# Causal attention on one core: where the probabilities above the diagonal become 0, and when P times V runs

**Profiler page.** One profiled execution on the slowest core, in us unless ns is written; L12 is line 12 of the kernel. 1 busy time (PEld: TensorE's weight loads), 2 busy tenths in 40 slices (PEclk: granted clock), 3 DMA queues, 4 the chain that ended last, 5 costly groups with the idle time before them and its releaser, 6 DMA issues.

```text
span 2810.9 us, 71698 instructions
## 1 busy us (share of the span) xinstructions
PE 2580.5 (92%) x24589; PEld 1617.6 (58%) x24589; DVE 2181.7 (78%) x4487; ACT 1923.0 (68%) x4985; POOL 1609.7 (57%) x1968
## 2 busy tenths in 40 slices
PE   5889888866887699999999999999999999999998
PEld 2333333322322376777777777777777777777774
DVE  3777787546999688888888888888888888888883
ACT  1466666755665477777777777777777777777775
POOL 0000000006777587777777777777777777777771
PEclk6799999977999899999999999999999999999999
DMA  4000102003433221122222222122212222222211
GB/s 151 1 14 14 27 14 53 18 0 110 130 127 128 71 57 51 51 70 56 57 56 71 61 57 55 50 80 56 55 51 70 56 57 56 71 61 57 54 49 30
DMA packets 175272, 165.30 MB, mean 59 GB/s; under 512 B 42486, under 2 KB 149812, under 8 KB 174788
## 3 DMA queue, kind: packets, MB, share of 16 engines
q1 hardware_dynamic: 174916, 160.72, 20.3%
HBM read 63.03 MB, written 8.65 MB: 26 GB/s over the span
## 4 chain that ended last, share of the span: by engine, by line
PE 58%; ACT 6%; issue 2%; DVE 0%; DMA 0%; SPq 0%; POOL 0%; ACTq 0%; POOLq 0%
PE ps L1852 10%; PE ps L1897 7%; PE ps L1842 7%; PE ps L1873 6%; PE ps L1885 6%; PE ps L1858 6%; PE ps L1865 6%; PE ps L1941 2%; PE ps L1938 2%; PE ps L1881 2%; ACT L2109 1%; ACT lo_GT L2109 1%; PE ps L1919 1%; ACT lo_PR L2050 1%; PE ps L1931 1%
## 5 line engine op out<-in xcount | busy, mean ns | idle before, releaser
L1779 POOL TENSOR_TENSOR lo_TB<-lo_TB,lo_A 128x512 f32<-128x512 f32 x384 | 400.3, 1042 | 263.5 <-ACT lo_A L2075 259.2
L1773 POOL TENSOR_TENSOR lo_TB<-lo_TB,lo_RB 128x512 f32<-128x512 f32 x384 | 488.5, 1272 | 1.0 <-DVE lo_TB L2212 1.0
L616 DVE TENSOR_REDUCE ac_PM<-ps 128x1 f32<-128x512 f32 (+3 forms) x640 | 351.4, 605 | 128.2 <-PE ps L474 71.0
L1852 PE MATMUL ps<-lo_W,lo_XS 128*128 128x512 f32 x768 | 395.9, 597 | 20.0 <-DMA lo_W<-in_L_ffn_Wqkv 12.3
L2068 ACT ACTIVATE lo_PTS<-ps 96x512 f32<-96x512 f32 x384 | 227.9, 593 | 256.3 <-PE ps L1865 253.3
L2050 ACT ACTIVATE lo_PR<-ps,lo_NM 128x96 f32<-128x96 f32 x1536 | 396.7, 353 | 2.3 <-DVE lo_NM L2224 2.3
L1783 POOL TENSOR_TENSOR lo_PR<-lo_PR,lo_RI 128x384 f32<-128x384 f32 x384 | 317.3, 826 | 130.3 <-DVE lo_RI L2189 130.1
L597 ACT ACTIVATE ac_PT<-ps 128x1024 f32<-128x1024 f32 (+1 forms) x320 | 275.6, 896 | 147.7 <-PE ps L501 86.0
L2218 DVE TENSOR_REDUCE lo_SS<-lo_SQ 128x8 f32<-128x512 f32 x384 | 260.7, 679 | 56.0 <-ACT lo_SQ L2063 48.7
L1858 PEld LDWEIGHTS ps<-ident,lo_TB 128*128 128x128 f32 x1536 | 192.4, 142 | 193.2 <-issue 176.4
L1897 PE MATMUL ps<-lo_W,lo_XS 128*128 128x256 f32 x768 | 268.7, 431 | 0.0
(11 more groups left out here) (267 smaller groups left out, 5681.3 us busy)
## 6 DMA issues: line engine op xcount, KB each, us to landing
lo_VB<-lo_VT SPq DMA_DIRECT2D x384, 96.0 KB, 2.2
sm_BS<-b_rows SPq DMA_DIRECT2D x128, 256.0 KB, 3.2
lo_VA<-lo_VT SPq DMA_DIRECT2D x384, 64.0 KB, 1.9
lo_VA<-lo_VT SPq DMA_DIRECT2D x384, 32.0 KB, 1.8
lo_XS<-xa SPq DMA_DIRECT2D x192, 32.0 KB, 1.9
lo_W<-in_L_ffn_Wqkv SPq DMA_DIRECT2D x24, 256.0 KB, 2.9
lo_XS<-xb SPq DMA_DIRECT2D x46, 128.0 KB, 2.3
ac_QS<-q_stack SPq DMA_DIRECT2D x16, 224.0 KB
```

The source lines that it names most:

```text
L616: dve.tensor_reduce(PM[:, st % 2, j, i, h:h + 1], bank("p1", k)[:, 0:w], AX.X, ALU.max, negate=True).then_inc(s.p1_maxed, 1)
L1773: pool.tensor_tensor(tb, tb, rb, ALU.add).then_inc(s.rotated, 1)
L1779: pool.tensor_tensor(tb, tb, A[:, g, :].unsqueeze(2).to_broadcast([P, 2 * GH, DH]), ALU.mult).then_inc(s.scaled, 1)
L1852: pe.matmul(c.ps[:, QK_B[par], :], XS[:, j % 2, :], W[:, g, 0:2 * GD], start=True, stop=True).then_inc(s.qk_done, 1)
```

**Starting point.**

| | before |
|---|---|
| time, median of 3 runs | 2812.61 us (2811.77 to 2814.84) |
| the profiled execution: its own time, its span | 2812.75 us, 2810.9 us |
| PE busy over the span | 2580.5 us (92%) |
| VectorE (DVE) busy | 2181.7 us (78%) |
| ScalarE (ACT) busy | 1923.0 us (68%) |
| GpSimd (POOL) busy | 1609.7 us (57%) |
| first and last reduction for the maxima, L616 | 67.9 us, 552.3 us |
| first and last mask product of L505 | 74.9 us, 565.5 us |

**Task.**

```python
c_kv = x @ W_DKV
k = (c_kv @ W_UK).reshape(b, t, h, hd)
v = (c_kv @ W_UV).reshape(b, t, h, hd)
q = (x @ W_UQ).reshape(b, t, h, hd)
scores = jnp.einsum('bqhd,bkhd->bhqk', q, k) * scale
causal = jnp.tril(jnp.ones((t, t), dtype=bool))
scores = jnp.where(causal, scores, jnp.asarray(-jnp.inf, scores.dtype))
probs = jax.nn.softmax(scores, axis=-1)
ctx = jnp.einsum('bhqk,bkhd->bqhd', probs, v).reshape(b, t, d)
```

**Patch.** The two mask products of `s2` (L505) are gone: the scores above the diagonal are exponentiated as they are. VectorE then takes, on the 128 diagonal units, the minimum of 2x128 columns of PT and a constant KEEP that is 0 above the diagonal and 3e38 elsewhere, in place. The PE waits for this before it multiplies by V, and does that product one unit later (at odd units for the pair that began three units before). The turned context, the copy of the context and the copy of V for the next pair move by one unit (or step) too. The mask products of `p1` (L478) stay.

```diff
-CONTEXT_AT = [FIRST_UNIT[st + 1] + 2 for st in range(len(ALL_STEPS))]
+CONTEXT_AT = [FIRST_UNIT[st + 1] + 3 for st in range(len(ALL_STEPS))]
...
+def on_diagonal(n):
+    return n - FIRST_UNIT[STEP_OF[n]] >= 4 * ALL_STEPS[STEP_OF[n]][1]
+
+def masked_units(n):
+    return sum(on_diagonal(u) for u in range(n))
...
-        MKQ = sb("MKQ", [P, 2, P], BF16)
+        KEEP = sb("KEEP", [P, 2, P])
...
+            sp.dma_start(KEEP[:, :, :], keep_kq).then_inc(d.keep, 16)
...
-                if st % CHUNKS == 1 and st // CHUNKS + 1 < PAIRS:
+                if st % CHUNKS == 2 and st // CHUNKS + 1 < PAIRS:
                     values(st // CHUNKS + 1)
...
                 mm = pe.matmul(c.ps[:, 2 * (n % 2) + h, q0:CH], KS[64 * h:64 * h + USED, u, P * j:P * (j + 1)],
-                               QS[64 * h:64 * h + USED, u, CH * b + q0:CH * (b + 1)], start=True, stop=j < 4 * b)
-                if j >= 4 * b:
-                    for half in range(2):
-                        mm = pe.matmul(c.ps[:, 2 * (n % 2) + h, q0:q0 + P], EYE[rows, half, :], MKQ[rows, half, :],
-                                       start=False, stop=half == 1)
+                               QS[64 * h:64 * h + USED, u, CH * b + q0:CH * (b + 1)], start=True, stop=True)
...
                 pe.wait_ge(s.exped, n + 2)
+                after(pe, s.masked, masked_units(n + 2))
...
-                if n >= 2 and n % 2 == 0:
-                    before = STEP_OF[n - 2]
-                    attend(before, n - 2 - FIRST_UNIT[before])
+                if n >= 3 and n % 2 == 1:
+                    before = STEP_OF[n - 3]
+                    attend(before, n - 3 - FIRST_UNIT[before])
...
-                if j == 0 and st >= 1:
+                if j == 1 and st >= 1:
                     leave(st - 1)
...
+            def causal_part(n):
+                st = STEP_OF[n]
+                q0 = (n - FIRST_UNIT[st] - 4 * ALL_STEPS[st][1]) * P
+                dve.wait_ge(s.exped, n + 1)
+                pt = PT[:, n % 4, :, q0:q0 + P]
+                dve.tensor_tensor(pt, pt, KEEP[:, :, :], ALU.min).then_inc(s.masked, 1)
...
             for n in range(ALL_UNITS_AC):
                 search(searched(n), searched(n + 1))
                 if searched(n) < ALL_UNITS_AC == searched(n + 1):
                     lowest(STEPS[-1])
+                if n >= 1 and on_diagonal(n - 1):
+                    causal_part(n - 1)
                 if n in CONTEXT_AT:
                     context(CONTEXT_AT.index(n))
+            causal_part(ALL_UNITS_AC - 1)
...
-        "c_mask_kq": np.where(q > np.arange(P)[None, :], -1e30, 0.0).astype(bf16),
+        "c_keep_kq": np.ascontiguousarray(np.broadcast_to(np.where(q > np.arange(P)[None, :], 0.0, 3e38)[:, None, :], (P, 2, P))).astype(f32),
```

More of the change, by code:

```diff
@@ L305 @@
 ROOM = (4, 5, 7)
-CAUSAL_COUNTERS = ("vs_ready p1_scored p1_maxed m_neg m_a m_b m_c m_d m_turned m_kept s_done exped attended "
+CAUSAL_COUNTERS = ("vs_ready p1_scored p1_maxed m_neg m_a m_b m_c m_d m_turned m_kept s_done exped masked attended "
                    "ctx_left ctx_turned ctx_sum ctx_done")
@@ L365, in room_uses, with causal_phase @@
     return {u: (ROOM[k % 3], uses[k - 3] if k >= 3 else None) for k, u in enumerate(uses)}
-def causal_phase(nc, c, m, q_stack, k_stack, mask_qk, mask_kq, ahead):
+def causal_phase(nc, c, m, q_stack, k_stack, mask_qk, keep_kq, ahead):
     with ExitStack() as ctx:
@@ L388, in causal_phase @@
         s = Counters(nc, ctx, "ac_", CAUSAL_COUNTERS)
-        d = Counters(nc, ctx, "acd_", "stack0 stack1 masks zero")
+        d = Counters(nc, ctx, "acd_", "stack0 stack1 masks keep zero")
         stack = (d.stack0, d.stack1)
@@ L401, in _ @@
         def _(sp):
-            for dst, src in ((MQK, mask_qk), (MKQ, mask_kq), (EYE, c.ident_bf)):
+            for dst, src in ((MQK, mask_qk), (EYE, c.ident_bf)):
                 for h in range(2):
@@ L446, in _ @@
         def _(pe):
-            pe.wait_ge(d.masks, 192)
+            pe.wait_ge(d.masks, 128)
             pe.wait_ge(d.zero, 1)
@@ L496, in s2 @@
                 q0 = max(0, j - 4 * b) * P
-                rows = slice(64 * h, 64 * h + 64)
                 after(pe, s.exped, n - 1)
@@ L645, in search @@
                     p1_max(STEP_OF[n], n - FIRST_UNIT[STEP_OF[n]])
+            def causal_part(n):
[4 more added lines that the diff above has]
+                dve.tensor_tensor(pt, pt, KEEP[:, :, :], ALU.min).then_inc(s.masked, 1)
+            dve.wait_ge(d.keep, 16)
             search(0, searched(0))
@@ L892, in attention_and_quant @@
                       t["c_ones_rows"], q_stack, k_stack)
-        causal_phase(nc, c, m, q_stack, k_stack, t["c_mask_qk"], t["c_mask_kq"], ahead)
+        causal_phase(nc, c, m, q_stack, k_stack, t["c_mask_qk"], t["c_keep_kq"], ahead)
         quant_phase(nc, c, m, ahead[0])
```

**After the run.** Slower: a run takes 1.0% more time than it did.

The changed kernel takes 2844.3 us (median of 4, 2841.5 to 2846.8) against 2813.7 us for the kernel before (median of 4, 2811.8 to 2816.7): a ratio of 1.0105, 95% interval 1.0093 to 1.0117. It is slower by 1.05%, about 30 us, and outside the range of 2768 to 2820 us. The profiled execution took 2843.4 us with a span of 2841.3 us.

A forecast was written before the change was run, and what follows sets the result against it. In attention, about 500 of 2812.6 us, no engine is full and the engines wait for one another in turn. The terms -20 - 25 + 27 = -18 us gave 2795 us, range 2768 to 2820.

The forecast's parts named there:

- the mask products that go: Attention, second scores: removing 512 mask products, right between scores and exponential, was booked as a gain of 20 us.
- moving P times V one unit later: Attention: the PE's 40 us wait for exponentials ahead of P times V should mostly go; 25 us gain booked.
- VectorE's minima: Attention: 128 minima at 0.42 us add 54 us on VectorE; 27 us booked against the change.
- The range of 14 to 28 us: Mask products at about 0.055 us each: 28 us in a row, 14 us if the two heads' halves overlap.
- needs only an exponential: P times V, one unit later, needs only an exponential the scores ahead of it needed anyway; part of 25 us gain.
- VectorE's 128 idle us: VectorE's idle time in attention takes about half the minima's 54 us; the rest makes the PE wait for banks, 27 us.
- the other side: Attention: all 54 us fall on the PE-VectorE loop, the moved wait only changes name: 2839 us; chance of slower 0.20.
- VectorE as the engine that paces the stage: Attention: VectorE expected to become the pacing engine, its reductions and minima rising from 351 to some 405 us within 500.

The follow-up runs named there:

- free minima: Changed kernel with the same 128 minima, but of KEEP with KEEP into a spare tile, nothing waiting for them and masking left out: 2822.4 us, ratio 1.0033.

**Why the prediction was wrong.**

The forecast was a gain of 18 us; the change costs 30 us, and the two are 48 us apart. The sum booked gains of 20 us for the mask products that go and of 25 us for moving P times V one unit later, and a cost of 27 us for VectorE's minima, which set the probabilities above the diagonal to 0.

**The main cause** of the slower kernel is the cost of VectorE's minima: 1.41%, 40 us. Without the minima and the wait for them the changed kernel ran in 0.9964 of the time before; with them it takes 1.0105. The cost has two parts of nearly equal size. With the same minima computed in the same places on a constant, with nothing waiting for them, it took 1.0033: so 19 us are VectorE's time, and 20 us are P times V waiting for its minimum (each uncertain by about 5 us).

**The largest step that failed: the two gains, booked at 20 + 25 = 45 us, gave 10 us together.** This is 35 of the 48 us, and it alone turns the sign: even with the minima at the 27 us that were booked, a gain of 10 would have left the kernel 17 us slower.

The move, booked at 25 us, gave 10 alone. The kernel before with only P times V moved one unit later ran in 0.9965 of the time. The wait of 40 us for the exponential did go, down to 0.9 us. But PE, VectorE and ScalarE wait for one another in turn, and the PE, freed there, waits at the next place: its waits for the reductions rose from about 120 to 133 us, and those for issue with them. A wait removed from one engine is worth what the loop gives, here a quarter.

The mask products, booked at 20 us, gave 9.6, with them alone left out of the kernel before (0.9966). The range of 14 to 28 us took the PE's time for the kernel's.

The gains don't add either. Products and move together gave 0.9964, 10 us, as much as each alone; the sum of the two falls short by 9 us, uncertain by about 6. One reading is that both make the PE earlier, and that what then limits it is the same: the PE's weight loads for the first scores wait 146 us for the reductions in that kernel, against 121 in the kernel before. Another is the clock that was granted to the PE (last section): 0.89 in that kernel against 0.94 in the kernel before, from 60 to 560 us. No run separates the two.

**The other step that failed: the moved product "needs only an exponential", and the minima cost only VectorE's time.** This is the other 13 us (40 measured, 27 booked). The duration was right: 0.42 us forecast, 417 ns measured, 51 us in all against 54. The Trainium skill, "VectorE: DVE Perf Modes", section on the TRN2 errata, gives (N + 151) / 0.96 ns for the fp32 tensor_tensor add, checked there for N of 512 and 2048. Carried over to the minimum with N = 256 it is an estimate of 424 ns; the trace's 417 agrees within 2%. As pure load 19 of the 51 us reached the end, against 27 booked on the ground that VectorE's 128 idle us can take about half: its gaps did absorb more than half.

What had no term in the sum was the dependency, another 20 us. The idle time was read as capacity, but a new operation on the way from ScalarE to PE also brings its place in VectorE's queue. The minima stood behind the next unit's reductions, so that the last one of a step began on average 3.3 us after its exponential had ended, and 54 of 64 products with a minimum started within 0.35 us of its end. While the PE stands there, no new scores come: behind one such wait of 1.64 us VectorE was out of scores for 1.20 us and ScalarE for 2.40. Moving each minimum ahead of the reductions, with the same load and the same dependency, gave back 0.40%, 11 of the 20 us (uncertain by about 6), and cut the waits put down to minima ahead of P times V from 35.4 to 2.9 us. So the place in the queue is shown to matter, and by the medians it is about half of that part. The rest was not settled: there the minima wait for exponentials for 15 us instead of 6, and the reductions now stand behind the minima, which are two places where it can lie.

**The near hit of the other side was partly luck.** The prediction named as the strongest way to a slower kernel that all 54 us of minima fall on the loop and that the wait of the moved product only changes its name, less 28 us for the products: 2839 us, against 2844.3 measured. The change of name is what happened. But the load cost 19 us and not 54, the dependency had no price there beyond the lost gain of the move, and the gain was 10 us and not 28; the errors cancel.

**VectorE as the engine that paces the stage** was only half right. It was busy for 49.3 of 60 us in the middle of the stage, so it was not full there. That its part is a matter of when each result comes, rather than of how much it has to do, is argued from this and from the run with the minima ahead; the 19 us of pure load were not taken apart further.

**The move was needed all the same.** With the minima but P times V at its old place the kernel took 1.0541 of the time before, 154 us more: the reductions of a whole unit and the minimum then lie in front of a product that the PE has already come to. Beside the minima the move is thus worth about 120 us, though alone it gives 10; how much of the 120 is the lower clock of that kernel wasn't separated.

So the steps that the runs give are -10 us (products and move together), +19 us (VectorE's time) and +20 us (waiting for the minimum), together +29 us against the measured 30. They must add up, since each is measured from the one before it; in another order they would have other sizes.

**What to carry to other kernels.**

Work moved from the busiest engine to one with gaps has two prices, its time and its place in that engine's queue; when the engine that gave it away must wait for it in order, look up what stands ahead of it in the other queue and issue it first, or leave the consumer more distance (one unit more was worth about 120 us here; still more was not tried). Where engines wait for one another in turn, don't add the waits that two edits remove: each edit alone gave 10 us here and both together 10 us. A run with the same load but no dependency separates the two prices in one go.

**What the runs showed of the hardware that was not expected.**

The clock that the PE was granted differed between the kernels. Mean over the stage (view by windows, the PE's granted clock is the third number from the end, 1.00 being 2.4 GHz): the kernel before,

```profile
75.00:566.00 491.00, 438.10 (x3955) 173.22 (x3951) 362.74 (x755) 323.33 (x413) 29.57 (x131) 0.96 0.07 20
```

the changed kernel,

```profile
74.00:594.00 520.00, 433.50 (x3429) 153.31 (x3425) 403.42 (x879) 322.17 (x413) 31.52 (x131) 0.92 0.07 19
```

and the one with minima and the move undone:

```profile
74.00:709.00 635.00, 503.05 (x3443) 179.20 (x3439) 407.11 (x882) 326.48 (x413) 30.42 (x131) 0.80 0.06 16
```

It did not simply follow how long the PE stood. From 60 to 560 us, the kernel before and the changed kernel without minima:

```profile
60.00:560.00 500.00, 439.28 (x3928) 173.51 (x3928) 366.54 (x762) 321.32 (x409) 30.45 (x135) 0.94 0.09 24
...
60.00:560.00 500.00, 447.18 (x3452) 157.66 (x3450) 366.49 (x762) 319.61 (x412) 30.84 (x135) 0.89 0.08 23
```

The second was busier by the profile, was granted less, and was still 10 us faster. What lowered the clock is open.

The clock does not explain the 40 us of the minima: over the whole program the changed kernel was granted 0.952 to 0.954 in its runs, without the minima 0.950 to 0.955, and with free minima 0.949 to 0.952. Against the kernel before it may have a part, of unknown size. In 17 runs of that kernel itself a lower clock went with a longer time, from 2810.5 us at 0.961 to 2821.8 us at 0.955. The mean over runs was 0.959 for the kernel before, 0.961 without its mask products, 0.957 with the move alone, and 0.953 with both: so a lower clock may have eaten the second of the two gains. In the kernel with minima and the move undone, granted 0.80 over the stage, it may have taken a share of the 154 us.

The releaser named beside an idle time can be misleading when an instruction waits for two engines: 53 of the 56 us that the changed kernel's P times V seemed to wait for exponentials vanished once it no longer waited for the minima.
